# Splitting the expert weights: whole raw loads ahead of the halves' place, over eight tiles, in place of three staging buffers

## The chip, the cores and the metric

The kernel runs on one core of a Trainium2 chip. The metric is the device time of one execution in microseconds; a time of several runs is their median.

## The reference

Two things are computed one after the other. A recurrence of 64 steps over a state of 64 x 512, each step a fourth-order Runge-Kutta step whose four stages each hold one product with a 512 x 512 coupling matrix; and a mixture-of-experts FFN over the 4096 rows that the recurrence leaves.

```python
def _derivative(q, p, drive, coupling, bias):
    i_couple = jnp.tanh(q) @ coupling.T
    dq = q - q ** 3 / 3.0 - p + drive + i_couple + bias
    dp = EPSILON * (q + ALPHA - BETA * p)
...
yg = xf @ shared_gw.T
y, g = jnp.split(yg, 2, axis=-1)
shared = jax.nn.silu(g) * y @ shared_dw.T
scores = jax.nn.sigmoid(xf @ gate_w.T)
_, topk_idx = jax.lax.top_k(scores + gate_bias, TOPK)
...
for e in range(N_EXPERTS):
    gu = xf @ up_w[e].T
    g_e, u_e = jnp.split(gu, 2, axis=-1)
    h = jax.nn.silu(g_e) * u_e
    out = out + h @ down_w[e].T * we[:, None]
...
x = x + (shared + out)
```

There are 8 experts with hidden width 352 and top 2 of 8; the shared FFN of width 704 is held as two more experts (numbers E and E + 1).

## The kernel before, in words

The 4096 rows are 32 tiles of 128 rows, and a tile is 2 steps of the recurrence, so 8 Runge-Kutta stages (`GS`). Every engine has a program written out by hand, with a loop over tiles and, in `tile_part`, over the stages `i` of 0 to 7; the order of the lines is the order of the engine's queue, and semaphores are the only link between engines.

*The chain of a stage.* ScalarE makes tanh of the state (L593), its fp16 high half (L595) and a square (L596). VectorE makes the low half of tanh (L791). TensorE multiplies by the coupling matrix (L1030 and L1031 with the high half, 32 products; L1035 with the low half, 16 products). In the meantime VectorE computes the rest of the derivative (L728, L741, L747, `base`) and then the new state from PSUM (L766, or L762 and L764 where a step ends, with a clamp). POOL computes the velocity of p (L502), ScalarE scales it (L601), POOL adds it (L513). Behind the state update VectorE has short operations of the step's sums (L716, L775, L779 or L783 and L785). In stage 4 it also prepares the drive of the next tile (`drive_of`, L716), which SyncE loads with L341 once stage 2 is done with the buffer.

*The FFN.* A tile's state rows are sent to the shared FFN in the next tile: TensorE does the router, the up-projections (L1054), the transposes (L1061) and the down-projections (L1068) between the stages of the chain. SyncE turns the rows round with a DMA transpose (L371) at the start of the tile, once they are complete. Rows are grouped by expert in device memory; from tile 8 (`XTILE`) on two expert slots are worked off in each tile, and what is left after the last tile is the tail.

*The weights.* TensorE multiplies fp16 halves: every fp32 weight is scaled by 2^8 and kept as a high half and a low half in SBUF. They are made in pieces of 512 columns (256 for the last of an up-projection). An expert has 9 pieces, and tiles 0 to 4 (`WTILES`) split two experts each, 18 pieces spread over the 8 stages by `PIECES_OF`: the shared ones in tile 0, two of the eight in each of tiles 1 to 4. A piece is loaded by SyncE into one of three staging buffers (`STG`), which are the buffers of the expert rows and results, unused so early; `piece_load` (L288) waits until the piece three before it has been split. ScalarE makes the high half (`piece_hi`, L298). The low half is made by VectorE from raw and high (L312), or, for the last piece of every stage, by POOL (L309), which needs the raw weights scaled first by ScalarE (L300). In the queues ScalarE's pieces stand between the velocity and the tanh of the next stage, VectorE's mostly between `base` and the state update (in stages 0, 5 and 6 the last one, `SPLIT_LATE`, stands behind the update), POOL's behind the stage's own operations. SyncE's piece loads of a tile stand behind L371:

```python
def piece_load(eng, pos, n):
    src, pp, cols, _, _ = piece(pos, n)
    b = n % STG
    split_wait(eng, pos, n - STG)
    eng.dma_start(stage_buf[b][0:pp, 0:cols], src).then_inc(s[f"w_in{b}"], 16)
```

## Time and profile before

| | us |
|---|---|
| median of 3 runs | 1426.66 |
| their range | 1425.93 to 1429.4 |
| the profiled execution | 1422.3 |
| its span, first to last instruction | 1420.6 |
| tile 0 | 49.0 |
| tiles 1 to 4 together | 191.4 |
| tiles 5 to 7 together | 108.1 |

The profile is of one execution; what lies around its span is 1.7 us. Busy time and share of the span are given per engine: TensorE (PE) 1243.0 us, 88%; VectorE (DVE) 1067.5 us, 75%; POOL 835.9 us, 59%; ScalarE (ACT) 642.1 us, 45%. The end of a tile is read as the end of VectorE's eighth state update in it. The row "PEclk" of the page gives the granted TensorE clock in tenths of full speed in 40 slices.

### The profile page before, as it was taken

The page shows a single profiled execution, that of the slowest core. Times are in us where ns is not written, and L with a number is a line of the kernel's source. Part 1 is how long each engine was busy: PE and PEld are TensorE (multiplying, and loading weights), DVE is VectorE, ACT ScalarE, POOL GpSimd, SP SyncE. Part 2 cuts the span into 40 slices and gives each one's busy share as a digit, 9 for nine tenths or more (in the row PEclk, how much of TensorE's full clock was granted, in tenths as well). Part 3 has the DMA queues.
Part 4 walks back from the last instruction along what each step waited for, and adds up shares of the span by engine and source line. Part 5 has one row for each costly group of instructions (what it writes and reads, how often), then busy time and mean ns, then how long its engine had stood idle before and what let it go on. Part 6 is the DMA issues. An engine that isn't in the chain of part 4 may idle for free.

```text
span 1420.6 us, 46000 instructions
## 1 busy us (share of the span) xinstructions
PE 1243.0 (88%) x17700; PEld 894.5 (63%) x17700; DVE 1067.5 (75%) x3036; ACT 642.1 (45%) x1684; POOL 835.9 (59%) x1006
## 2 busy tenths in 40 slices
PE   3566666777999999999999999999999999998996
PEld 3544545555767676767676767677777767655553
DVE  7679778888888888888888888888888979641111
ACT  5656555434444444444444444444444444321221
POOL 6657666656565766675757666666666566542222
PEclk8788778999999999999999999999999999999999
DMA  4333443211232434342434343333333344365654
GB/s 150 114 114 116 127 127 98 62 24 62 47 89 58 91 62 91 61 91 52 90 62 91 62 91 61 84 69 77 76 76 66 61 85 69 65 162 84 85 87 60
DMA packets 179557, 117.20 MB, mean 82 GB/s; under 512 B 136912, under 2 KB 146512, under 8 KB 179344
## 3 DMA queue, kind: packets, MB, share of 16 engines
q1 hardware_dynamic: 163216, 76.16, 24.5%
q0 software_dynamic: 16128, 38.09, 13.3%
q8 instruction: 146, 2.39, 0.7%
q14 instruction: 67, 0.55, 0.1%
HBM read 39.95 MB, written 47.00 MB: 61 GB/s over the span
## 4 chain that ended last, share of the span: by engine, by line
PE 55%; DVE 18%; issue 8%; POOL 8%; ACT 7%; DMA 2%; SPq 1%; POOLq 0%; DVEq 0%; ACTq 0%
PE ps_g L1054 13%; PE ps_u L1054 13%; PE ps_y L1068 10%; PE ps_rk L1030 6%; PE ps_rk L1035 6%; PE ps_rk L1031 5%; POOL expert_rows L529 2%; ACT tanh L593 2%; DVE tanh L741 2%; DVE th L791 2%; PE ps_t L1061 2%; ACT th L595 2%; POOL vel L502 2%; DVE q L766 2%; DVE tanh L728 1%
## 5 line engine op out<-in xcount | busy, mean ns | idle before, releaser
L1030 PE MATMUL ps_rk<-th,cw 128*128 128x64 f16 x4096 | 292.2, 198 | 128.8 <-ACT th L595 118.6
L1030 PEld LDWEIGHTS ps_rk<-th,cw 128*128 128x128 f16 x4096 | 271.4, 101 | 149.6 <-ACT th L595 125.1
L1068 PE MATMUL ps_y<-w,ht 128*128 (+3 forms) x1224 | 290.6, 383 | 1.7 <-DVE ht L934 1.6
L1031 PE MATMUL ps_rk<-th,cw 128*128 128x64 f16 x4096 | 292.0, 198 | 0.0
L593 ACT ACTIVATE tanh<-q 128x256 f32<-128x256 f32 x257 | 99.3, 386 | 387.9 <-DVE q L766 254.8
L1054 PE MATMUL ps_g<-w,x_t 128*128 x864 | 263.8, 318 | 12.1 <-DMA x_t<-expert_rows 6.1
L1031 PEld LDWEIGHTS ps_rk<-th,cw 128*128 128x128 f16 x4096 | 266.7, 101 | 6.2
L1054 PE MATMUL ps_u<-w,x_t 128*128 x864 | 263.4, 317 | 0.0
L502 POOL TENSOR_TENSOR vel<-q,p 128x256 f32<-128x256 f32 x256 | 224.4, 876 | 57.1 <-DVE q L766 41.3
L513 POOL TENSOR_TENSOR p<-p,vel 128x256 f32<-128x256 f32 x192 | 143.1, 746 | 189.4 <-DVE base L747 110.7
L1054 PE MATMUL ps_g<-w,qp 128*128 128x352 f16 x768 | 235.0, 319 | 0.0
L1054 PE MATMUL ps_u<-w,qp 128*128 128x352 f16 x768 | 234.4, 318 | 0.0
L547 POOL DMA_INDIRECT result<-y,tok x72 | 114.9, 1596 | 126.4 <-ACT y L637 95.8
L1068 PEld LDWEIGHTS ps_y<-w,ht 128*128 128x128 f16 (+1 forms) x1224 | 113.3, 99 | 120.4 <-issue 7.4
L601 ACT ACTIVATE vel<-vel 128x256 f32<-128x256 f32 x256 | 106.0, 414 | 159.7 <-POOL vel L502 159.7
L1035 PE MATMUL ps_rk<-th,cw 128*128 128x64 f16 x4096 | 174.9, 199 | 0.2 <-DVE th L791 0.2
L791 DVE SCALAR_TENSOR_TENSOR th<-tanh,th 128x256 f16<-128x256 f32 x256 | 108.4, 424 | 63.1 <-ACT tanh L596 60.0
L930 DVE SCALAR_TENSOR_TENSOR hid<-ps_u,hid 128x352 f32<-128x352 f32 x136 | 70.5, 518 | 113.0 <-ACT hid L616 113.0
L1035 PEld LDWEIGHTS ps_rk<-th,cw 128*128 128x128 f16 x4096 | 149.9, 102 | 0.5 <-DVE th L791 0.3
L616 ACT ACTIVATE hid<-ps_g 128x352 f32<-128x352 f32 x136 | 62.3, 458 | 139.2 <-PE ps_u L1054 139.2
L1054 PEld LDWEIGHTS ps_g<-w,x_t 128*128 128x128 f16 x864 | 85.8, 99 | 57.0 <-issue 14.7
L500 POOL TENSOR_TENSOR ref<-q,drv 128x256 f32<-128x256 f32 x64 | 56.9, 888 | 107.2 <-DVE q L764 101.7
(141 smaller groups left out, 2254.6 us busy)
## 6 DMA issues: line engine op xcount, KB each, us to landing
result<-res SPq DMA_DIRECT2D x33, 256.0 KB, 2.0
drv<-in_drive SPq DMA_DIRECT2D x64, 128.0 KB, 2.1
res<-in_rows SPq DMA_DIRECT2D x32, 256.0 KB, 3.3
x_t<-in_up SPq DMA_DIRECT2D x30, 256.0 KB, 2.8
y<-in_up SPq DMA_DIRECT2D x20, 256.0 KB, 2.9
x_t<-in_down SPq DMA_DIRECT2D x10, 256.0 KB, 2.5
y<-in_down SPq DMA_DIRECT2D x10, 256.0 KB, 2.7
x_t<-in_down SPq DMA_DIRECT2D x10, 192.0 KB, 2.5
```

Of the source, the lines that this page charges most:

```text
L502: tt(vel[:], q[k][:], p[k][:], ALU.subtract).then_inc(s["v_rdy"], 1)
L513: tt(p[k + 1][:], p[0][:], vel[:], ALU.add).then_inc(s["p_rdy"], 1)
L547: pool.indirect_dma_start(out=out[:, :], out_offset=bass.IndirectOffsetOnAxis(ap=tok[pos.xjobs(x) % TAGS][:, 0:1], axis=0), in_=y[pos.xjob ...
L593: act.activation(tanh, src[:], ACT.Tanh).then_inc(s["tanh_rdy"], 1)
L601: act.activation(vel[:], vel[:], ACT.Copy, scale=STEP[k] * EPS * BETA).then_inc(s["w_rdy"], 1)
L791: stt(th[:, 1], tanh, ST, th[:, 0], ALU.mult, ALU.subtract).then_inc(s["tl_rdy"], 1)
L930: stt(hid[:], ps_u[:, 0:H], SH / (SW * SX), hid[:], ALU.mult, ALU.mult).then_inc(s["h_rdy"], 1)
L1030: mm(ps_rk[:, o], lo, th[:, 0, k], start=o == k == 0, stop=False)
L1031: mm(ps_rk[:, o], hi, th[:, 0, k], start=False, stop=False)
L1035: last = mm(ps_rk[:, o], cw[:, 0, k, o * P:(o + 1) * P], th[:, 1, k], start=False, stop=o == k == NC - 1)
L1054: last = mm(ps[:, 0:H], x[:, a, k], weights(P, b, (2 * k + half) * H, H), start=k == 0 and a == b, stop=k == NC - 1 and a == 1)
L1068: last = mm(ps_y[:], ht[0:hn, a, k], weights(hn, b, UP + k * N, N), start=first and k == 0 and a == b, stop=final and k == len(HK) - 1 and ...
```

## The change

The halves of all experts and their raw weights share one array, `arena`. An expert now has 7 pieces: one per 128 rows of the up-projection (704 columns, four of them) and three of the down-projection (512 columns). High and low half of a piece stand side by side, and the raw piece stands 3072 fp16 places (`AHEAD`) behind the place of its halves, so that the halves of a piece overwrite raw weights that have been split already. `up_load` brings an expert's up-projection in one DMA (128 x 2816, 1.44 MB), `down_load` its down-projection in three. The end of the array is also what holds the expert rows and one result buffer later.

The split goes over tiles 0 to 7: 16 pieces in stages 2 to 7 of tile 0 (the 14 of the shared experts and two more), then one piece in every stage up to stage 5 of tile 7. From tile 1 on the low half is made one stage after the high half. POOL takes the down-projection's pieces, and of the eight experts also the fourth of the up-projection. On VectorE the low halves stand ahead of the state update in tile 0, and behind it from tile 1 on; on ScalarE the scaling for POOL stands behind the tanh group from tile 1 on. `XTILE`, the tile from which expert slots are worked off, is 8 before and after.

```diff
-PIECES = [(c, min(N, UP - c), P) for c in range(0, UP, N)] + [(UP + k * N, N, HK[k][1]) for k in range(len(HK))]
-PT = 2 * len(PIECES)
 FIRST = NC + 1
-WTILES = (E + 2) // 2
-STG = 3
...
-SPLIT_LATE = (0, 5, 6)
+PIECES = [(2 * H, P)] * NC + [(N, hn) for _, hn in HK]
+PIECE_AT = [2 * sum(cols for cols, _ in PIECES[:n]) for n in range(len(PIECES))]
+W16 = 2 * WC
+AHEAD = 3 * 2 * N
+PER = len(PIECES)
+NP = (E + 2) * PER
+BY_POOL = [n % PER >= (NC if n < 2 * PER else PER // 2) for n in range(NP)]
+
+HI_AT = {}
+for n in range(NP):
+    g = (2, 2, 3, 3, 4, 4, 4, 5, 5, 5, 6, 6, 6, 7, 7, 7)[n] if n < 16 else GS + n - 16
+    HI_AT.setdefault(g, []).append(n)
+LO_AT = {g + (g >= GS): at for g, at in HI_AT.items()}
+LOAD_AT = {}
+for e in range(E):
+    g = max(1, PER * e - 3)
+    LOAD_AT[g] = (e, True)
+    LOAD_AT[g + 2] = (e, False)
+XFIRST_TILE = max(LO_AT) // GS + 1
...
-        w = sb("w", [P, E + 2, 2, WC], F16)
+        arena = sb("arena", [P, (E + 2) * W16 + AHEAD], F16)
+        w = arena[:, 0:(E + 2) * W16].rearrange("p (e c) -> p e c", c=W16)
+        late = [arena[:, (E + 2) * W16 + i * 2 * N:(E + 2) * W16 + (i + 1) * 2 * N] for i in range(3)]
...
+        def piece(n):
+
+            e, k = divmod(n, PER)
+            cols, pp = PIECES[k]
+            at = e * W16 + PIECE_AT[k]
+            raw = arena[0:pp, at + AHEAD:at + AHEAD + 2 * cols].bitcast(F32)
+            return raw, arena[0:pp, at:at + cols], arena[0:pp, at + cols:at + 2 * cols]
+
+        def up_load(eng, e):
+
+            at = e * W16 + AHEAD
+            eng.dma_start(arena[:, at:at + 2 * UP].bitcast(F32), up[e - 2 if e >= 2 else E + e]).then_inc(s[f"w_up{e}"], 16)
...
+        def split_until(eng, n):
+
+            eng.wait_ge(s["w_lo"], FIRST + n - sum(BY_POOL[:n]))
+            if sum(BY_POOL[:n]):
+                eng.wait_ge(s["w_lo_pool"], sum(BY_POOL[:n]))
+
+        def piece_hi(eng, n):
+            raw, hi, _ = piece(n)
+            e, k = divmod(n, PER)
+            if k == 0:
+                eng.wait_ge(s[f"w_up{e}"], 16)
+            if k == NC:
+                eng.wait_ge(s[f"w_down{e}"], 16 * len(HK))
+            split_until(eng, max(n - 1, 0))
+            eng.activation(hi, raw, ACT.Copy, scale=SW).then_inc(s["w_hi"], 1)
...
+            for e in range(2):
+                up_load(sp, e)
+                down_load(sp, e)
+
             sp.wait_ge(s["zeroed"], 1)
...
                 for i in range(GS):
-                    if weights:
-                        for n in PIECES_AT[i]:
-                            piece_load(sp, pos, n)
+                    if pos.tiles(GS, 0, i) in LOAD_AT:
+                        e, is_up = LOAD_AT[pos.tiles(GS, 0, i)]
+                        (up_load if is_up else down_load)(sp, e + 2)
...
-                    if weights:
-                        for n in PIECES_AT[i]:
-                            piece_hi(act, pos, n)
+                    for n in HI_AT.get(pos.tiles(GS, 0, i), ()):
+                        piece_hi(act, n)
+                        if pos.tile == 0 and BY_POOL[n]:
+                            piece_scaled(act, n)
                     if chain:
                         tanh_of(pos, i + 1)
+                        for n in HI_AT.get(pos.tiles(GS, 0, i), ()):
+                            if pos.tile > 0 and BY_POOL[n]:
+                                piece_scaled(act, n)
...
-                    if weights and i in SPLIT_LATE:
-                        piece_lo(dve, pos, [n for n in PIECES_AT[i] if not BY_POOL[n]][-1])
+                    if pos.tile > 0:
+                        for n in LO_AT.get(pos.tiles(GS, 0, i), ()):
+                            if not BY_POOL[n]:
+                                piece_lo(dve, n)
```

How the rows of the queues move is shown at three places. On ScalarE, stage 0 of tile 1, before (L601 scales the velocity, L298 is a high half, L300 the scaling for POOL, L593 the tanh of the next state):

```order
L601 ACTIVATE vel<-vel 128x256
L298 ACTIVATE w<-x_t 128x512
L298 ACTIVATE w<-y 128x512
L298 ACTIVATE w<-x_t 128x512
L300 ACTIVATE x_t<-x_t 128x512
L593 ACTIVATE tanh<-q 128x256
```

and with the change (L612 is the velocity, L306 a high half, L604 the tanh):

```order
L612 ACTIVATE vel<-vel 128x256
L306 ACTIVATE arena<-arena 128x704
L604 ACTIVATE tanh<-q 128x256
L606 ACTIVATE th<-tanh 128x256
L607 ACTIVATE tanh<-q 128x256
```

Three high halves and a scaling ahead of tanh have become one high half. On VectorE, stages 6 and 7 of tile 1, before (L312 is a low half, L791 the low half of tanh, L747 `base`, L762 and L764 the state update):

```order
L312 SCALAR_TENSOR_TENSOR w<-x_t,w 128x256
L791 SCALAR_TENSOR_TENSOR th<-tanh,th 128x256
L725 SCALAR_TENSOR_TENSOR q<-q 128x256
L728 SCALAR_TENSOR_TENSOR tanh<-tanh,q 128x256
L741 SCALAR_TENSOR_TENSOR tanh<-tanh,q 128x256
L747 SCALAR_TENSOR_TENSOR base<-p,tanh 128x256
L312 SCALAR_TENSOR_TENSOR w<-y,w 128x512
L762 SCALAR_TENSOR_TENSOR base<-ps_rk,base 128x256
L764 TENSOR_SCALAR q<-base 128x256
L783 SCALAR_TENSOR_TENSOR p<-p,vel 128x256
L785 TENSOR_SCALAR p<-p 128x256
L791 SCALAR_TENSOR_TENSOR th<-tanh,th 128x256
```

and with the change (L320 is a low half, L806 the low half of tanh, L777 and L779 the state update):

```order
L320 SCALAR_TENSOR_TENSOR arena<-arena 128x704
L806 SCALAR_TENSOR_TENSOR th<-tanh,th 128x256
L740 SCALAR_TENSOR_TENSOR q<-q 128x256
L743 SCALAR_TENSOR_TENSOR tanh<-tanh,q 128x256
L756 SCALAR_TENSOR_TENSOR tanh<-tanh,q 128x256
L762 SCALAR_TENSOR_TENSOR base<-p,tanh 128x256
L777 SCALAR_TENSOR_TENSOR base<-ps_rk,base 128x256
L779 TENSOR_SCALAR q<-base 128x256
L798 SCALAR_TENSOR_TENSOR p<-p,vel 128x256
L800 TENSOR_SCALAR p<-p 128x256
L320 SCALAR_TENSOR_TENSOR arena<-arena 128x704
L806 SCALAR_TENSOR_TENSOR th<-tanh,th 128x256
```

The low half that stood between `base` and the state update now stands behind the update, ahead of the low half of tanh. On SyncE, the first loads after the constants, before (L332 and L335 are stores, L292 a piece):

```order
L332 DMA result<-res 128x512
L335 DMA expert_rows<-io 128x521
L292 DMA x_t<-in_up 128x512
L292 DMA y<-in_up 128x512
L292 DMA x_t<-in_up 128x512 x2
L292 DMA y<-in_up 128x512
L292 DMA x_t<-in_up 128x256
L292 DMA x_t<-in_down 128x512
L292 DMA y<-in_down 128x512
L292 DMA x_t<-in_down 96x512
```

and with the change (L283 an up-projection, L289 pieces of a down-projection, L352 the drive load):

```order
L283 DMA arena<-in_up 128x2816
L289 DMA arena<-in_down 128x512 x2
L289 DMA arena<-in_down 96x512
L283 DMA arena<-in_up 128x2816
L289 DMA arena<-in_down 128x512 x2
L289 DMA arena<-in_down 96x512
L343 DMA result<-res 128x512
L346 DMA expert_rows<-io 128x521
L283 DMA arena<-in_up 128x2816
L289 DMA arena<-in_down 128x512 x2
L289 DMA arena<-in_down 96x512
L352 DMA drv<-in_drive 128x256
```

Both shared experts are asked for ahead of the stores, the first of the eight experts behind them and ahead of the drive.

## Rows read from the trace of the kernel before

**Rows 1.** The page: busy time of each engine over the span.
```profile
PE 1243.0 (88%) x17700; PEld 894.5 (63%) x17700; DVE 1067.5 (75%) x3036; ACT 642.1 (45%) x1684; POOL 835.9 (59%) x1006
```

**Rows 2.** Table of stretches, one per tile (tiles 0, 5, 6, 7).
```profile
core 0: us, PE busy (x) PEld busy (x) DVE busy (x) ACT busy (x) POOL busy (x), PEclk, DMA share, GB/s
0.00:49.00 49.00, 19.71 (x384) 18.52 (x384) 36.06 (x76) 29.31 (x67) 33.55 (x86) 0.83 0.44 136
...
240.40:277.40 37.00, 27.13 (x472) 21.33 (x472) 28.82 (x87) 14.82 (x41) 23.62 (x29) 0.90 0.19 59
277.40:313.30 35.90, 26.85 (x472) 21.14 (x472) 29.67 (x91) 14.41 (x43) 18.85 (x24) 0.90 0.12 31
313.30:348.50 35.20, 26.11 (x472) 20.26 (x472) 29.17 (x88) 14.44 (x40) 22.55 (x28) 0.95 0.26 62
```

**Rows 3.** Waits in tile 2: total us, times, longest.
```profile
ACT w L298 <- DMA x_t<-in_up: 4.8, 2, 4.6
```

**Rows 4.** Timeline (start, us, engine; idle before), start of tile 2: SyncE, ScalarE, VectorE.
```profile
98.20 1.26 SPq L371 DMA_TRANSPOSE io<-qp  x1
99.51 0.58 SPq L292 DMA_DIRECT2D x_t<-in_up  x1
...
97.84 0.42 ACT L601 ACTIVATE vel<-vel 128x256 f32<-128x256 f32 x1 [0.46 <-POOL vel L502]
102.90 0.63 ACT L298 ACTIVATE w<-x_t 128x512 f16<-128x512 f32 x1 [4.64 <-DMA x_t<-in_up]
...
103.57 0.69 DVE L312 SCALAR_TENSOR_TENSOR w<-x_t,w 128x512 f16<-128x512 f32 x1 [4.52 <-ACT w L298]
```

**Rows 5.** Groups by shape, 8 to 240.4 us: the pieces.
```profile
line engine op names shapes xcount | busy us, mean ns | idle before us <-releasers
...
L298 ACT ACTIVATE w<-x_t 128x512 f16<-128x512 f32 x40 | 24.3, 620 | 21.9 <-DMA x_t<-in_up 20.1 <-DMA x_t<-in_down 1.4
...
L312 DVE SCALAR_TENSOR_TENSOR w<-x_t,w 128x512 f16<-128x512 f32 x25 | 20.9, 836 | 22.7 <-ACT w L298 22.6
L309 POOL TENSOR_TENSOR w<-y,w 128x512 f16<-128x512 f32 x15 | 19.8, 1320 | 7.9 <-ACT y L300 7.8
...
L312 DVE SCALAR_TENSOR_TENSOR w<-y,w 128x512 f16<-128x512 f32 x15 | 11.3, 753 | 0.5 <-ACT w L298 0.5
...
L298 ACT ACTIVATE w<-x_t 128x256 f16<-128x256 f32 x10 | 4.0, 403 | 0.0
```

**Rows 6.** Timeline of one stage of tile 6: three engines; waits of the whole tile.
```profile
299.70 0.41 DVE L766 SCALAR_TENSOR_TENSOR q<-ps_rk,base 128x256 f32<-128x256 f32 x1
...
301.26 0.42 DVE L791 SCALAR_TENSOR_TENSOR th<-tanh,th 128x256 f16<-128x256 f32 x1 [0.26 <-ACT tanh L596]
...
302.85 0.42 DVE L747 SCALAR_TENSOR_TENSOR base<-p,tanh 128x256 f32<-128x256 f32 x1
...
303.51 0.41 DVE L766 SCALAR_TENSOR_TENSOR q<-ps_rk,base 128x256 f32<-128x256 f32 x1
...
300.15 0.39 ACT L593 ACTIVATE tanh<-q 128x256 f32<-128x256 f32 x1 [1.54 <-DVE q L766]
...
298.69 0.72 POOL L513 TENSOR_TENSOR p<-p,vel 128x256 f32<-128x256 f32 x1 [0.53 <-ACT vel L601]
...
ACT tanh L593 <- DVE q L766: 12.4, 6, 3.2
...
ACT tanh L593 <- DVE q L764: 5.2, 2, 3.0
```

**Rows 7.** Timeline in tile 1: POOL and VectorE behind a state update.
```profile
80.51 1.15 POOL L309 TENSOR_TENSOR w<-y,w 128x512 f16<-128x512 f32 x1 [0.83 <-ACT y L300]
...
80.82 1.12 DVE L716 SCALAR_TENSOR_TENSOR drv<-drv,bias_sb 128x256 f32<-128x256 f32 x1
```

**Rows 8.** DMA: a stretch of the table, and landing of the drive loads (L341).
```profile
0.00:20.00 20.00, 5.55 (x98) 5.27 (x99) 12.10 (x25) 10.87 (x24) 11.15 (x62) 1.00 0.56 178
...
DMA to landing us min/median/max: 1.9/2.1/4.2
```

More of the change, by code:

```diff
@@ L194, in build @@
         res = sb("res", [P, N])
-        x_t = [sb(f"x_t{i}", [P, 2 * NC, P], F16) for i in range(2)]
-        y = [sb(f"y{i}", [P, N]) for i in range(2)]
+        x_t = [late[i].rearrange("p (c t) -> p c t", t=P) for i in range(2)]
+        y = [late[2].bitcast(F32), sb("y1", [P, N])]
         ident = sb("ident", [P, P])
@@ L241, in build @@
         s = {n: ctx.enter_context(nc.semaphore(n)) for n in names}
[L242 to L243 removed]
+        first_buf = [half.bitcast(F32) for half in late]
         def all_sent(eng, groups):
@@ L397, in result_out, with tile_part @@
                 sp.dma_start(out[r0:r0 + P, :], res[:]).then_inc(s["stored"], 16)
-            def tile_part(pos, chain, weights, ffn, experts, last=False):
+            def tile_part(pos, chain, ffn, experts, last=False):
                 if ffn:
@@ L549, in add_result, with tile_part @@
                     in_=y[pos.xjobs(x) % 2][:], in_offset=None, compute_op=ALU.add).then_inc(s["y_free"], 16)
-            def tile_part(pos, chain, weights, before):
+            def tile_part(pos, chain, before):
                 for i in range(GS):
@@ L637, in weighted, with tile_part @@
                 act.activation(y[slot % 2][:], ps_y[:], ACT.Identity, scale=ws[slot % TAGS]).then_inc(s["y_rdy"], 1)
-            def tile_part(pos, chain, weights, ffn, experts, before):
+            def tile_part(pos, chain, ffn, experts, before):
                 for i in range(GS):
@@ L939, in shared_out, with tile_part @@
                 stt(res[:], ps_y[:], 1.0 / (SW * SH), res[:], ALU.mult, ALU.add).then_inc(s["res_rdy"], 1)
-            def tile_part(pos, chain, weights, ffn, experts, before, more):
+            def tile_part(pos, chain, ffn, experts, before, more):
                 g, table = route_of(pos.tile) or (0, ROUTE_LAST)
@@ L958, in tile_part @@
                         routing(g, table[i][2])
-                    if weights:
-                        for n in [n for n in PIECES_AT[i] if not BY_POOL[n]][:-1 if i in SPLIT_LATE else None]:
-                            piece_lo(dve, pos, n)
+                    if pos.tile == 0:
+                        for n in LO_AT.get(i, ()):
+                            if not BY_POOL[n]:
+                                piece_lo(dve, n)
                     if ffn and i == 6:
@@ L975, in tile_part @@
                         hidden(pos, i // 2)
-                    if weights and i in SPLIT_LATE:
-                        piece_lo(dve, pos, [n for n in PIECES_AT[i] if not BY_POOL[n]][-1])
+                    if pos.tile > 0:
+                        for n in LO_AT.get(pos.tiles(GS, 0, i), ()):
+                            if not BY_POOL[n]:
+                                piece_lo(dve, n)
                     if before and i == 0:
```

102 lines of the change are left out of this document (39 added, 63 removed), and 2 rows, old and new, of the table names.

## The prediction

> **What bounds the kernel now.** I read the table of stretches first, cut at every eighth state update on VectorE, so that one row is one tile [rows 2]. Tile 0 takes 49.0 us. Tiles 1 to 4, which carry weight pieces, end at 240.4: 191.4 us, or 47.9 each. Tiles 5, 6 and 7 do the same chain and shared FFN without pieces and take 37.0, 35.9 and 35.2, on average 36.0. From tile 8 on the expert slots load TensorE, which over the span is 88% busy [rows 1], and the change touches nothing there. A tile with pieces is thus 11.9 us dearer than a bare one. The question is how much of 4 x 11.9 = 47.6 us comes back, and what the same work costs where it stands now.
>
> Two things make up the 11.9 us. The first is a wait for a DMA: in tile 2 ScalarE waits 4.8 us for in_up [rows 3]. The timeline shows why. SyncE issues the tile's first piece load only behind the transpose of the state rows (L371), at 99.51; by the time it has landed and ScalarE starts at 102.90, ScalarE has been idle 4.64 us, and VectorE's low half at 103.57 still stands before the state update [rows 4]. Tiles 1 to 4 all begin like this: 4 x 4.6 = 18 us. The second is the pieces themselves: 47.6 - 18 = 29 us for 72 pieces, 0.4 us each. They are exposed because two or three high halves stand before tanh on ScalarE, and most low halves before the state update on VectorE.
>
> **What the change does, part by part.** The same elements are split, in 70 pieces in place of 90. By row a high half costs ScalarE 0.62 us at 512 columns and 0.40 at 256, a low half costs POOL 1.32 [rows 5], 1.15 undisturbed [rows 7], and VectorE 0.69 undisturbed [rows 4], 0.75 and 0.84 on average [rows 5]. No row has 704 columns. Drawn on in a straight line (with VectorE's 0.41 and POOL's 0.72 at 256 columns [rows 6]) they are estimates of 0.78 us on ScalarE, 0.90 on VectorE and 1.5 on POOL; for VectorE the bounds are 0.75, the 512-column mean, and 1.15, the stretched 0.84 times 704/512. I take 0.9, since most of its places are free of POOL's pieces.
>
> *Loads.* They wait for no buffer, and those of experts 1 to 7 are issued nine to eleven stages ahead of their first piece. The 18 us of DMA waits go. What is late next at a tile's start is the state chain itself.
>
> *Tiles 1 to 7 without pieces*: 7 x 36.0 = 252 us, against 348.5 - 49.0 = 299.5 now [rows 2].
>
> *22 pieces on VectorE in tiles 1 to 7.* They stand behind the state update and ahead of the residual of tanh (L791). Its input comes 1.15 us after the update (300.11 to 301.26), and VectorE waits 0.26 us for it in the stage shown [rows 6]; in the eight stages of tile 6, of which the rows show one, the work ahead of it ends 0.3 to 1.1 us after the update. So between nothing and 0.8 us of the 0.9 are hidden, and the rest is paid wherever VectorE sets the stage, as here: base (L747) ends 3.2 us after the update and the next update follows with no wait for TensorE. Stage by stage I get 0.8, 0, 0.6, 0.6, 0.9, 0.65, 0.4 and 0.1 us, for the stage that begins with this update; the second is free because TensorE's up-projection sets it. The 22 pieces fall on them two to three times each, which sums to 11.6 us. The ends are 0 and 22 x 0.9 = 20.
>
> *32 pieces on POOL.* The rescaling on ScalarE (as long as a high half, 0.6 to 0.8) now stands before the velocity and delays it by about 0.6 us. In the stage shown POOL ended at 299.41, 0.7 us ahead of the update at 300.11 [rows 6]. With 0.6 of delay and a piece of 1.15 to 1.5 it runs 1.1 to 1.4 us past it. There VectorE's short operation behind the update waits: at 80.82 L716 took 1.12 us, where 0.41 is usual, while POOL was in the piece of 80.51 and then in the next operation [rows 7]. Stages in which TensorE sets the end or POOL is done early pay nothing; I take 0.7 us behind stage 2, 1.1 behind stage 4, 0.2 behind stage 5 and 0.1 behind stage 3, together 8.6 us. The ends are 0 and 32 x 0.7 = 22.
>
> *High halves on ScalarE* I cost at nothing: in tile 6 it waits 12.4 + 5.2 = 17.6 us for the update ahead of tanh, 1.54 in the stage shown, and there is room for 0.62 to 0.78 [rows 6]. If the velocity is late as well the cover is about gone in stages 4 and 5, and 0.3 us would be paid there.
>
> *Together* 252 + 11.6 + 8.6 = 272.2 us for tiles 1 to 7, 38.9 each, which is 27.3 us less than now.
>
> *Tile 0* gets worse. It splits 16 pieces with 10,112 columns, where it had 18 with 8,704, and in six stages in place of eight. Stage 0 loses a low half before the update and falls from 14.2 to 13.4; stage 1 takes 4.1, a bare stage at the lower clock. In stages 2 and 3 two low halves stand between base (3.2 us, as above) and the update: 3.3 + 2 x 0.9 + 0.5 = 5.6, and 6.0 with the clamp. In stage 4 the update comes after 4.1, but ScalarE is free of the velocity only 2.3 us into it (98.26 against the tile's start at 95.9 [rows 4]) and then has six operations of 0.62: tanh starts 6.0 us in, 2 us late. Stage 5 inherits these 2 us, reaches base after 5, and puts three low halves (2.7) before the update (0.4): 8.4 with 0.3 of waiting for the high halves. Stage 6 takes 4.7. Stage 7 has a tanh that is 0.8 late, a velocity held up by POOL's pieces of stage 6, and a high half that waits for POOL: 8.0. The sum is 54.3, so 5.3 us are lost. The ends are 49 and 60: nothing lost, and twice that.
>
> *Total*: 27.3 - 5.3 = 22.0 us gained. The profiled execution took 1422.3 us, 4.4 less than the median of the runs, and would take 1400.3; for the median I forecast 1426.7 - 22.0, about **1405 us**.
>
> *A rule against the rows.* VectorE's piece and POOL's velocity now start together behind the update. The rows show both kinds of meeting: L716 at 1.12 us, and 512-column low halves that average 0.75 to 0.84, so far less than 0.69 plus one POOL operation [rows 5, 7]. By them I add next to nothing. If either had to wait out the other, each of the 22 pieces would pay POOL's 0.72 [rows 6], 16 us, and the sum would be 1421. The Trainium skill (SBUF — State Buffer, section SBUF: two separate sides) says that a VectorE operation with two SBUF inputs and a GpSimd operation take a shared port pair as an exclusive lock for the whole instruction; by that rule 1421 would be right, and it is the third rival.
>
> **The rivals.**
> *First, the pieces hide fully.* For it: in tile 6 VectorE is busy for 29.7 of 35.9 us, POOL for 18.9, ScalarE for 14.4 [rows 2], and 3.1 low halves add under 3 us to VectorE. Against it: its idle time comes in small parts, and in the stage shown it is busy back to back up to the update. Tiles 1 to 7 would take 252 + 5 us, tile 0 51: 40.5 gained, 1386.
> *Second, slower: the big loads hold up the drive load.* SyncE issues both shared experts and expert 0 at once, 3 x (1.44 + 0.72) = 6.5 MB, ahead of the next tile's drive. VectorE needs that drive in stage 4, near 31 us by the sum above, with the whole chain behind it. Now the drive lands in 2.1 us, 4.2 at most; in the first 20 us the DMA engines moved 178 GB/s at a busy share of 0.56, so 318 if full [rows 8]. At 318, with the loads from 7 us on, all is through at 27 and nothing waits. At 178 it is 43: 12 us lost, 1417. It comes out slower once more than 26 us are lost, below about 130 GB/s (through at 57 us); at 115 it would be 32 lost against 22 gained, 1437. Against it: the low share says that requests were missing, not engines. The Trainium skill (DMA: Bandwidth & Descriptors, section Queues, rings and completion order) has each ring consumed in order, which is what would put the drive behind the weights; only the rate decides what it costs.
> *Third, POOL and VectorE exclude each other*, as above: 1421.
> *Fourth, no gain.* ScalarE's high half now waits until all low halves up to two pieces back are done, POOL's among them, and tanh is queued behind it. The gain is used up if the 54 pieces cost 0.8 us each, against 0.37 in my sum and 0.4 in the trace of before: 1428.
>
> **How the numbers follow.** Forecast 0.58, first rival 0.18, third 0.12, fourth 0.06, slower 0.06. The range leaves out the last two and the far side of the first: 1387 to 1422. A difference under 0.3% (4.3 us) can't be told from none here. Faster by more are the forecast, the first and the third: 0.88; within it the fourth, 0.06; slower 0.06.
>
> **What would show it.** Cut at the same eighth updates, tiles 1 to 7 take 38 to 40 us each; tile 0 about 54, with its sixth and eighth stages near 8; tile 8 and later change by under 1 us each. ScalarE no longer waits for in_up or in_down. VectorE's 704-column low halves have a median near 0.9 us. The short operation behind the update takes over 1 us where POOL's piece runs past it. It is wrong if tiles 1 to 7 stay above 42, if the drive lands after more than 8 us with VectorE waiting for it, or if tile 0 passes 60.

## The result and the profile after

| | before | after |
|---|---|---|
| median, us | 1428.03 (4 runs, 1425.93 to 1431.81) | 1404.43 (4 runs, 1395.25 to 1410.15) |
| profiled execution, its span | 1422.3, 1420.6 | 1402.56, 1400.8 |
| tile 0 | 49.0 | 55.9 |
| tiles 1 to 4 | 191.4 | 152.9 |
| tiles 5 to 7 | 108.1 | 119.6 |
| tiles 8 to 31 | 886.1 | 886.4 |
| behind tile 31 | 185.9 | 186.1 |

The ratio is 0.9863, with a 95% interval of 0.9817 to 0.9909: faster by 1.4%, and the forecast of 1405 holds. The interval stands for 13 to 26 us. The spans differ by 19.8 us, all of it in tiles 0 to 7: 27.1 us are gained in tiles 1 to 7, 6.9 lost in tile 0 and 0.5 lost behind them.

The page of the changed kernel (it answers to [rows 1]; the third row from the end is the granted clock in tenths, the last two the busy share and the rate of the DMA engines, 35 us to a slice):

```profile
span 1400.8 us, 45974 instructions
## 1 busy us (share of the span) xinstructions
PE 1235.7 (88%) x17700; PEld 885.1 (63%) x17700; DVE 1070.3 (76%) x3018; ACT 638.5 (46%) x1662; POOL 839.7 (60%) x1004
## 2 busy tenths in 40 slices
...
PEclk9898999899999999999999999999999999999999
DMA  9122234112433333333434343334333334365554
GB/s 309 61 94 67 99 130 125 41 47 62 78 78 59 81 59 93 60 83 57 84 60 91 62 90 55 93 62 91 64 78 77 78 66 64 79 157 84 84 84 61
```

The busy time of the engines hardly differs from before: the gain is idle time. The first DMA slice is nearly full, at 309 GB/s. That is the block of first loads.

The table of stretches, cut at the eighth update, answers to [rows 2]: tile 0, tile 1, tile 6, and tiles 1 to 7 in one row.

```profile
core 0: us, PE busy (x) PEld busy (x) DVE busy (x) ACT busy (x) POOL busy (x), PEclk, DMA share, GB/s
0.00:55.90 55.90, 21.04 (x384) 19.80 (x384) 38.70 (x76) 29.08 (x64) 31.27 (x84) 0.95 0.59 196
55.90:92.30 36.40, 27.59 (x468) 21.09 (x468) 29.74 (x66) 22.78 (x53) 24.22 (x28) 0.89 0.29 90
...
246.60:288.50 41.90, 29.90 (x472) 22.16 (x472) 36.65 (x95) 22.23 (x56) 26.94 (x30) 0.85 0.15 44
55.90:328.30 272.40, 196.42 (x3300) 147.84 (x3300) 238.44 (x613) 153.35 (x376) 189.34 (x212) 0.89 0.28 88
```

Tiles 1 to 7 take 36.5, 39.2, 39.2, 38.0, 37.9, 41.9 and 39.7 us. Tile 6 is the dearest.

How far can such lengths be trusted? e1 and e11 below edit nothing in tiles 1 to 7, and these take 271.6 and 271.4 us there against 272.4. Tiles 8 to 31, which no edit touches, take between 880.8 and 894.5 us over all profiled runs. So a difference of about 1 us in tiles 1 to 7 says nothing, and the total of a single run can be several us off for reasons behind tile 7.

ScalarE's waits in tiles 1 to 7 (total us, times, longest) answer to [rows 3]:

```profile
engine line waited for: us in total, times, longest us
ACT tanh L604 <- DVE q L781: 49.0, 37, 2.9
...
ACT vel L612 <- POOL vel L513: 24.6, 23, 2.6
...
ACT arena L306 <- DVE arena L320: 1.0, 4, 0.3
```

No wait for in_up or in_down is left. A high half waits for earlier low halves 1.0 us in all.

The pieces by shape in tiles 1 to 7, for [rows 5]:

```profile
line engine op names shapes xcount | busy us, mean ns | idle before us <-releasers
...
L320 DVE SCALAR_TENSOR_TENSOR arena<-arena 128x704 f16<-128x704 f32 x22 | 25.0, 1135 | 0.0
...
L317 POOL TENSOR_TENSOR arena<-arena 128x704 f16<-128x704 f32 x8 | 12.5, 1564 | 0.0
...
L306 ACT ACTIVATE arena<-arena 128x704 f16<-128x704 f32 x30 | 23.4, 780 | 1.0 <-DVE arena L320 1.0
```

ScalarE's 780 ns and POOL's 1564 are as estimated (0.78, 1.5). VectorE's 1135 is not: the estimate was 0.90.

### The profile page after: what moved, and what is told of

It is laid out like the page before. It is cut to its first block, busy times and chain, and to the rows that moved or that the text cites. A ratio compares the mean times of both kernels' runs of the same rounds, so it can differ in the third digit from the quotient of the medians.

```text
span 1400.8 us, 45974 instructions
## 1 busy us (share of the span) xinstructions
PE 1235.7 (88%) x17700; PEld 885.1 (63%) x17700; DVE 1070.3 (76%) x3018; ACT 638.5 (46%) x1662; POOL 839.7 (60%) x1004
## 3 DMA queue, kind: packets, MB, share of 16 engines
q0 software_dynamic: 16128, 38.09, 13.6%
## 4 chain that ended last, share of the span: by engine, by line
PE 58%; DVE 21%; POOL 7%; issue 6%; ACT 5%; DMA 1%; SPq 0%; POOLq 0%; DVEq 0%; ACTq 0%
PE ps_g L1072 14%; PE ps_u L1072 14%; PE ps_y L1086 10%; PE ps_rk L1048 6%; PE ps_rk L1053 6%; PE ps_rk L1049 6%; POOL expert_rows L540 2%; DVE tanh L756 2%; DVE th L806 2%; ACT tanh L604 2%; DVE q L781 2%; PE ps_t L1079 2%; DVE tanh L743 2%; DVE arena L320 2%; ACT th L606 2%
## 5 line engine op out<-in xcount | busy, mean ns | idle before, releaser
L1048 PE MATMUL ps_rk<-th,cw 128*128 128x64 f16 x4096 | 285.4, 196 | 116.7 <-ACT th L606 105.2
L1048 PEld LDWEIGHTS ps_rk<-th,cw 128*128 128x128 f16 x4096 | 265.3, 100 | 136.2 <-ACT th L606 107.8
L1086 PE MATMUL ps_y<-arena,ht 128*128 (+3 forms) x1224 | 292.6, 385 | 1.7 <-DVE ht L949 1.6
L604 ACT ACTIVATE tanh<-q 128x256 f32<-128x256 f32 x257 | 99.6, 388 | 411.8 <-DVE q L781 273.8
L1049 PE MATMUL ps_rk<-th,cw 128*128 128x64 f16 x4096 | 285.2, 196 | 0.0
L1072 PE MATMUL ps_g<-arena 128*128 x864 | 262.9, 317 | 13.3 <-DMA arena<-expert_rows 6.9
L1049 PEld LDWEIGHTS ps_rk<-th,cw 128*128 128x128 f16 x4096 | 260.1, 100 | 6.5
L1072 PE MATMUL ps_u<-arena 128*128 x864 | 262.5, 317 | 0.0
L1072 PE MATMUL ps_g<-arena,qp 128*128 128x352 f16 x768 | 235.3, 319 | 0.0
L1072 PE MATMUL ps_u<-arena,qp 128*128 128x352 f16 x768 | 234.9, 318 | 0.0
L1086 PEld LDWEIGHTS ps_y<-arena,ht 128*128 128x128 f16 (+1 forms) x1224 | 113.9, 99 | 121.7 <-issue 9.7
L1053 PE MATMUL ps_rk<-th,cw 128*128 128x64 f16 x4096 | 171.5, 198 | 3.0 <-DVE th L806 2.7
L612 ACT ACTIVATE vel<-vel 128x256 f32<-128x256 f32 x256 | 105.9, 414 | 143.1 <-POOL vel L513 143.0
L1053 PEld LDWEIGHTS ps_rk<-th,cw 128*128 128x128 f16 x4096 | 146.4, 101 | 4.2 <-DVE th L806 4.2
L806 DVE SCALAR_TENSOR_TENSOR th<-tanh,th 128x256 f16<-128x256 f32 x256 | 108.1, 422 | 52.3 <-ACT tanh L607 49.7
L1072 PEld LDWEIGHTS ps_g<-arena 128*128 128x128 f16 x864 | 85.6, 99 | 57.8 <-issue 16.0
L781 DVE SCALAR_TENSOR_TENSOR q<-ps_rk,base 128x256 f32<-128x256 f32 x192 | 80.3, 418 | 53.4 <-PE ps_rk L1053 52.1
```

The lines of the kernel that those rows point to most:

```text
L604: act.activation(tanh, src[:], ACT.Tanh).then_inc(s["tanh_rdy"], 1)
L612: act.activation(vel[:], vel[:], ACT.Copy, scale=STEP[k] * EPS * BETA).then_inc(s["w_rdy"], 1)
L781: stt(q[k + 1][:], ps_rk[:], STEP[k] / (SW * ST), base[:], ALU.mult, ALU.add).then_inc(s["q_rdy"], 1)
L806: stt(th[:, 1], tanh, ST, th[:, 0], ALU.mult, ALU.subtract).then_inc(s["tl_rdy"], 1)
L1048: mm(ps_rk[:, o], lo, th[:, 0, k], start=o == k == 0, stop=False)
L1049: mm(ps_rk[:, o], hi, th[:, 0, k], start=False, stop=False)
```

## The experiments

Tile lengths are cut as above and come from one profiled execution per label. A label with one run has no interval; its tile lengths are what is read from it. The diffs are against the changed kernel unless another is named.

### Bare tiles, and each kind of piece alone

These three kernels leave out pieces from the 17th on, so their expert products use other weights; they serve for their time alone.

```diff
+SKIP = [n >= 16 for n in range(NP)]                    # e2_bare
+SKIP = [n >= 16 and not BY_POOL[n] for n in range(NP)] # e3_no_dve
+SKIP = [n >= 16 and BY_POOL[n] for n in range(NP)]     # e4_no_pool
 for n in range(NP):
+    if SKIP[n]:
+        continue
```

**e2_bare.** 

> The changed kernel without the 54 pieces from the 17th on (no high half, rescaling or low half in tiles 1 to 7; all loads stay; the expert products read the first shared expert's halves instead). Theory: tiles 1 to 7 take 252 us, 36.0 each, as tiles 5 to 7 did before, so the pieces cost 20 us of the 272.4 measured with the change. Rival (pieces nearly hidden, the tiles are slower for another reason such as the big loads or the clock): 265 us or more. Tile 0 stays at about 55.9 in both.

**e3_no_dve.** 

> As e2_bare, but only VectorE's 22 pieces of tiles 1 to 7 are left out (with their high halves); POOL's 32 stay. Theory by my sum: 252 + 8.6 = 261 us for tiles 1 to 7. Rival (POOL's pieces are the dear ones, since each holds up VectorE past the update): 266 or more. Other rival (POOL's pieces cost nothing alone, only meeting VectorE's): 253.

**e4_no_pool.** 

> As e2_bare, but only POOL's 32 pieces of tiles 1 to 7 are left out; VectorE's 22 stay. Theory by my sum: 252 + 11.6 = 264 us for tiles 1 to 7. Where VectorE's piece meets POOL's velocity it is stretched from 0.88 to 1.24 us, and without POOL's pieces this should remain, so up to 22 x 0.35 = 8 us more, 270, if the stretching is what costs. Rival (VectorE's pieces hide in its idle time): 255.

Their tiles 1 to 7 in the table of stretches, in this order (columns as above):

```profile
54.80:302.10 247.30, 184.31 (x3300) 142.07 (x3300) 202.47 (x592) 102.13 (x290) 142.68 (x180) 0.93 0.32 97
```

```profile
55.40:317.00 261.60, 192.65 (x3300) 149.28 (x3300) 216.64 (x591) 138.02 (x354) 181.84 (x212) 0.88 0.29 92
```

```profile
54.50:315.40 260.90, 191.28 (x3300) 147.02 (x3300) 223.60 (x614) 117.22 (x312) 149.60 (x180) 0.90 0.30 92
```

Bare tiles take 247.3 us, POOL's pieces alone make it 261.7, VectorE's alone 260.9, both 272.4. The runs took 1385.59, 1383.67 and 1391.49 us in all. So 54 pieces cost 25.1 us, 0.46 each: POOL's 32 cost 11.5 (with VectorE's there) to 14.4 (alone), VectorE's 22 cost 10.7 to 13.6.

The second row says more. With POOL's pieces alone VectorE runs the same instructions (591 against 592), and its busy time is 216.64 against 202.47 us. Its own instructions became 14.2 us longer, the tiles 14.4, and its idle time is the same: 44.8 us bare, 45.0 here. So on VectorE's side what POOL's pieces cost is the stretching of VectorE. Added up by line it is 5.5 us in the sums and the drive behind the update, 3.8 in the routing, 1.7 in the rest of the derivative and 1.7 in the state updates. Whether every stretched instruction is paid in full is not shown.

The granted TensorE clock also fell, from 0.93 to 0.88, and TensorE's busy time rose by 8.3 us. VectorE's waits for its products before the state update (L798 in these kernels) grew by only 2.2 us; e2 first, then e3:

```profile
DVE q L798 <- PE ps_rk L1070: 14.8, 11, 3.4
DVE q L798 <- PE ps_rk L1070: 17.0, 17, 2.3
```

In e4 VectorE's busy time is 21.1 us above the bare one and the tiles are 13.6 longer, so 7.5 us of it are hidden.

### Which part of the change brought the gain

In the kernel before, SyncE's piece loads of stage 0 were issued ahead of the transpose (e5), its low halves were all put behind the update as in the changed kernel (e9), and both (e10).

```diff
             def tile_part(pos, chain, weights, ffn, experts, last=False):
+                if weights:                                 # e5, e10
+                    for n in PIECES_AT[0]:
+                        piece_load(sp, pos, n)
                 if ffn:
                     rows_of_state(pos)
...
-                    if weights:
+                    if weights and i:                       # e5, e10
                         for n in PIECES_AT[i]:
                             piece_load(sp, pos, n)
...
-                    if weights:                             # e9, e10: ahead of next_state
-                        for n in [n for n in PIECES_AT[i] if not BY_POOL[n]][:-1 if i in SPLIT_LATE else None]:
-                            piece_lo(dve, pos, n)
...
-                    if weights and i in SPLIT_LATE:         # behind next_state
-                        piece_lo(dve, pos, [n for n in PIECES_AT[i] if not BY_POOL[n]][-1])
+                    if weights:
+                        for n in [n for n in PIECES_AT[i] if not BY_POOL[n]]:
+                            piece_lo(dve, pos, n)
```

**e5_before_loads_first.** 

> The kernel before with one move on SyncE: the loads of a tile's first three pieces stand ahead of the transpose of the state rows (L371). Theory (the 4.6 us at each start of tiles 1 to 4 are the load behind the transpose): ScalarE's wait for in_up there is gone or under 1 us, the first stage of tiles 1 to 4 falls from 8.3 to 9.1 us to 4.5 to 5.5, and tiles 1 to 4 take 175 us in place of 191.4. Rival (the staging buffers are not free earlier, so the load waits for the split of the last pieces in its place): under 5 us gained, 187 or more.

**e9_before_lo_late.** 

> The kernel before with all of VectorE's low halves behind the state update and ahead of the residual of tanh, as the change has them from tile 1 on; pieces, buffers and loads as before. Theory (part of the gain is this place, since VectorE idles 0.3 to 0.8 us there): tiles 1 to 4 gain 0.3 us per stage, 10 us, 182, and tile 0 about 2. Rival (the staging buffers come free later, so loads and high halves are late and eat it up): no change or slower, 190 or more.

**e10_before_both.** 

> The kernel before with both moves, loads first and low halves behind the update: three staging buffers and tiles 0 to 4 stay. Theory: the two gains add up to 25 us in tiles 1 to 4 (166), with tile 0 near 48, so this is within 5 us of the changed kernel or better, about 1400; whole loads and eight tiles are then not what the gain needs. Rival (the buffers bind, and only whole loads free them): 1415 or more.

| | tile 0 | tiles 1 to 4 | tiles 5 to 7 | us |
|---|---|---|---|---|
| before | 49.0 | 191.4 | 108.1 | 1425.51 (13 runs) |
| e5 | 48.9 | 173.8 | 107.8 | 1412.35 (1 run) |
| e9 | 52.1 | 198.8 | 108.7 | 1434.16 (1 run) |
| e10 | 51.3 | 183.7 | 107.0 | 1418.36 (10 runs) |

e5 alone takes 17.9 us off tiles 1 to 7 (299.5 to 281.6); the prediction had 18 for this term. The first stages of tiles 1 to 4 take 34.7 us together before, 18.1 in e5 and 16.6 with the change. The time of e5's one run is only 13.2 us below before; its tiles 8 to 31 took 893.5 us against 886.1. At the start of its tile 2 the load goes out ahead of the transpose (SyncE), and ScalarE takes the first high half at once (compare [rows 4]):

```profile
91.57 0.33 SPq L292 DMA_DIRECT2D x_t<-in_up  x1
93.96 1.83 SPq L371 DMA_TRANSPOSE io<-qp  x1
...
93.60 0.42 ACT L604 ACTIVATE vel<-vel 128x256 f32<-128x256 f32 x1 [0.46 <-POOL vel L505]
93.92 0.61 ACT L298 ACTIVATE w<-x_t 128x512 f16<-128x512 f32 x1
```

With e5 the 72 pieces cost 281.6 - 247.3 = 34.3 us, 0.48 each, against 0.46 in the changed kernel. Those are about the same price for a piece. The other 9.2 us that the changed kernel gains in tiles 1 to 7 fit with 54 larger pieces standing there and not 72, but no run changes their number alone: their place, and the 9.4 us that ScalarE still waits for loads in e5, are in the 9.2 as well. 17.9 + 9.2 - 6.9 (tile 0) = 20.2, and less the 0.5 behind tile 7 this is the 19.8 us by which the spans differ.

Late low halves are a loss where there are staging buffers, though both texts above expected a gain. e10 is 9.1 us dearer than e5 in tiles 1 to 7 (290.7), its ratio to before 0.9957 (0.9935 to 0.9979), and e9 8.0 dearer than before. A later low half frees its buffer later, and the load behind it starts later. ScalarE's waits for loads in e10, tiles 1 to 4:

```profile
ACT w L298 <- DMA y<-in_up: 12.9, 9, 2.3
ACT w L298 <- DMA x_t<-in_down: 8.0, 7, 1.5
ACT w L298 <- DMA x_t<-in_up: 3.5, 4, 1.7
...
ACT w L298 <- DMA y<-in_down: 2.4, 3, 1.3
```

They sum to 26.8 us, where the same four are 9.4 in e5 and 28.5 before. In the changed kernel no load waits for a low half of this kind, so this price is not there. Whether the place behind the update gains anything over the one ahead of it was not tried in the changed kernel.

### Where the low half stands

```diff
-                    if pos.tile > 0:
-                        for n in LO_AT.get(pos.tiles(GS, 0, i), ()):
-                            if not BY_POOL[n]:
-                                piece_lo(dve, n)
...
                     if chain:
                         tanh_rest(pos, i)
+                    if pos.tile > 0:
+                        for n in LO_AT.get(pos.tiles(GS, 0, i), ()):
+                            if not BY_POOL[n]:
+                                piece_lo(dve, n)
```

**e6_lo_after_tanh.** 

> The changed kernel with VectorE's low halves of tiles 1 to 7 behind the residual of tanh in place of ahead of it. POOL's velocity is over by then, so if the stretching (mean 1.14 us, 0.88 where POOL is not running) is the meeting with POOL, their mean falls to 0.9 to 1.0. The idle 0.3 to 0.8 us ahead of the residual are then unused. Theory by my sum: the two about cancel, tiles 1 to 7 take 270 to 276 us (272.4 with the change). Rival (the stretching cost its full 0.26 x 22 and the idle time hid nothing): 267. Other rival (TensorE waited for the residual): 268 or less, with TensorE's waits for L806 gone.

One run, 1406.85 us; tiles 1 to 7 take 277.8, 5.4 more than 272.4 and above that text's range. The wait that had covered part of the low half is there again (7.2 us, 15 times in the changed kernel):

```profile
DVE th L806 <- ACT tanh L607: 15.6, 34, 0.8
```

That is 8.4 us more of waiting, 0.38 for each of the 22 pieces. The stretching did not go away: 11 low halves still start within a POOL operation, and their mean is 1.04 us, not 0.9 to 1.0, which gives back 2.1 us. So the wait for tanh does hide part of a low half that stands ahead of it, as read from [rows 6], and hides more than the stretching costs.

### Kinds of piece by stage, and tile 0

```diff
-BY_POOL = [n % PER >= (NC if n < 2 * PER else PER // 2) for n in range(NP)]
+BY_POOL = [n % PER >= NC if n < 16 else (n - 15) % GS in (1, 2, 3, 7) for n in range(NP)]   # e7, e8
...
-                    if pos.tile == 0:                          # e8, ahead of next_state
-                        for n in LO_AT.get(i, ()):
-                            if not BY_POOL[n]:
-                                piece_lo(dve, n)
...
-                    if pos.tile > 0:                           # e8, behind it
+                    if True:
                         for n in LO_AT.get(pos.tiles(GS, 0, i), ()):
```

**e7_kinds_by_stage.** 

> The changed kernel, but from the 17th piece on the stage decides who makes the low half: POOL in stages 1, 2, 3 and 7, VectorE in 0, 4, 5 and 6, in place of the piece's place in its expert. By my costs per stage (VectorE 0 behind the up-projection, 0.65 and 0.4 and 0.1; POOL 0.7 and 0.1 and else nothing) the pieces cost 14 us, against 25 measured by leaving them out (my sum for the change had 20): tiles 1 to 7 take 265 us. Rival (what costs is the piece, not its place): 272 or more.

**e8_tile0_lo_late.** 

> As e7_kinds_by_stage, and in tile 0 too VectorE's low halves stand behind the state update. Theory: in the five stages of tile 0 with such pieces 0.3 to 0.8 us hide ahead of the residual of tanh, but a third high half in a stage now waits for a low half behind the update: 2 us gained, tile 0 at 53 to 54. Rival: the wait of the high half gives back more, tile 0 at 57 or more.

e7: 1400.97 us (1395.99 to 1406.95, 4 runs), ratio to before 0.9845 (0.9785 to 0.9905); tiles 1 to 7 take 271.8, which is no gain over 272.4, where the text above expected 265. VectorE has 27 pieces in place of 22, and 24 of them start within a POOL operation (below). e8: 1401.03 us (4 runs), 0.9839 (0.978 to 0.9898). Tile 0 takes 53.9 against 55.5 in e7, but tiles 1 to 7 take 274.7: what was put off out of stage 7 of tile 0 makes tile 1 last 39.2 where e7 has 37.0.

```diff
+            sp.wait_ge(s["consts_in"], 32)                     # e1
             for e in range(2):
                 up_load(sp, e)
                 down_load(sp, e)
+            for e in (6, 7):                                   # e11: experts 4 and 5, once more
+                at = e * W16 + AHEAD
+                for _ in range(1):
+                    sp.dma_start(arena[:, at:at + 2 * UP].bitcast(F32), up[e - 2]).then_inc(s["extra"], 16)
+                for k, (h0, hn) in enumerate(HK):
+                    sp.dma_start(piece(e * PER + NC + k)[0], down[e - 2, h0:h0 + hn, :]).then_inc(s["extra"], 16)
```

**e1_consts_first.** 

> The changed kernel, but SyncE waits for bias and gate bias to land before it issues the shared experts' loads. Theory (the 5.1 MB behind the small constants in the same DMA queues delay them: VectorE's first operation that needs them began at 8.28 us and at 7.20 before): it begins at about 7.2 again, stage 0 of tile 0 ends at 13.4 to 13.6 instead of 14.5, nothing else moves, the total is 1 us less than the changed kernel. Rival (the first update is late for another reason, such as the loads' issue time on SyncE): stage 0 stays at 14.5, or tile 0 gets longer because the loads land 2 us later.

e1: 1406.61 us (1398.0 to 1406.98, 6 runs), ratio to before 0.9872 (0.9841 to 0.9903). Stage 0 of tile 0 is 13.8 against 14.5, tile 0 55.1 against 55.9. The whole kernel does not show it. In the changed kernel VectorE waits 3.52 us for a constant that was issued 1.4 us ahead of the first big load; in e1 this is 2.76. But the eight other labels that keep the changed kernel's order there have waits of 2.86 to 3.49 and a stage 0 of 13.9 to 14.5 us, and before has 2.45 and 14.2. e1 lies just below the eight, so an effect of up to 0.7 us may be there, and it is not shown. Two rows of the changed kernel:

```profile
DMA to landing us min/median/max: 2.0/2.2/7.4
...
8.28 0.17 DVE L717 TENSOR_SCALAR bias_sb<-bias_sb 128x4 f32<-128x4 f32 x1 [3.52 <-DMA gb<-in_gate_bias]
```

The first of these rows is the landing of the drive loads (L352): 7.4 us for the one of tile 1, which is issued at 24.8 behind the big loads and lands at 32.2. VectorE takes it at 34.14, without a wait. There were 2 us to spare.

**e11_loads_twice.** 

> The changed kernel with 4.3 MB more to load at the start: experts 4 and 5 are also brought once between the shared experts and the stores. This is a dose for the second rival of the prediction (big loads ahead of the drive). With the change 6.5 MB were through at 29.9 us, 266 GB/s, and the drive issued at 24.8 landed at 32.2, about 2 us before VectorE needed it. Theory (the queues are in order, so the drive lands when the loads ahead have): 10.8 MB are through at 46 us, the drive lands at 46 to 48, VectorE waits for it 12 to 14 us in stage 4 of tile 0 and tile 0 takes 67 to 70 us. Rival (a later small load slips past the big ones): tile 0 stays at 56.

One run, 1407.94 us. Tile 0 takes 62.0, 6.1 more, less than that text's theory and more than its rival. Two stretches of the table (the last two columns are the DMA engines' share and rate), and VectorE's wait for the drive:

```profile
0.00:20.00 20.00, 5.48 (x137) 5.23 (x138) 11.19 (x25) 8.36 (x20) 10.21 (x62) 1.00 0.89 291
20.00:49.00 29.00, 7.87 (x158) 7.12 (x154) 17.00 (x34) 12.37 (x27) 12.28 (x14) 0.64 0.93 322
...
32.61 0.41 DVE L789 SCALAR_TENSOR_TENSOR q<-ps_rk,base 128x256 f32<-128x256 f32 x1
43.31 0.43 DVE L739 SCALAR_TENSOR_TENSOR drv<-drv,bias_sb 128x256 f32<-128x256 f32 x1 [10.29 <-DMA drv<-in_drive]
```

With 10.8 MB in place of 6.5 MB the drive lands at 43.3, which is 286 GB/s from the first issue at 5.5, and VectorE waits 10.3 us for it. The sixth stage grows by 7.3 (8.63 to 15.95), less than the wait; ScalarE, which was late there, may make up for it meanwhile, but that was not tried. The second rival's mechanism is real; at 6.5 MB it stops 2 us short.

### Who goes first, VectorE's piece or POOL's velocity

In the trace of the changed kernel (start, us, engine) a low half meets a running velocity in tile 1, and in tile 2 starts ahead of one:

```profile
87.51 0.41 DVE L794 SCALAR_TENSOR_TENSOR q<-q,drv 128x256 f32<-128x256 f32 x1
87.84 1.41 DVE L320 SCALAR_TENSOR_TENSOR arena<-arena 128x704 f16<-128x704 f32 x1
89.17 0.41 DVE L806 SCALAR_TENSOR_TENSOR th<-tanh,th 128x256 f16<-128x256 f32 x1
...
87.67 0.83 POOL L513 TENSOR_TENSOR vel<-q,p 128x256 f32<-128x256 f32 x1 [0.56 <-DVE q L781]
...
93.30 0.88 DVE L320 SCALAR_TENSOR_TENSOR arena<-arena 128x704 f16<-128x704 f32 x1
...
93.46 1.31 POOL L513 TENSOR_TENSOR vel<-q,p 128x256 f32<-128x256 f32 x1 [0.23 <-DVE p L800]
```

The velocity that began at 87.67 ends at 88.50; the low half, begun at 87.84, ends at 89.25, 0.75 us behind it. Of the 22 low halves in tiles 1 to 7, 13 start within a tensor operation of POOL, 12 of them within a velocity, and each ends 745 to 750 ns after it, whatever was left of it: ten take 1.41 us and three 0.98. The nine others take 0.88. Where the low half is first, it is undisturbed and the velocity takes 1.31 in place of 0.73; this occurs six times, and the velocity ends 584 to 588 ns after the low half. Of e7's 27 low halves 24 are stretched so, by 0.53 us.

```diff
                 p_ready(pool, pos, i)
+                for n in LO_AT.get(g - 1, ()):      # on top of e7
+                    if n >= 16 and not BY_POOL[n]:
+                        pool.wait_ge(s["w_lo"], FIRST + n + 1 - sum(BY_POOL[:n + 1]))
                 tt(vel[:], q[k][:], p[k][:], ALU.subtract).then_inc(s["v_rdy"], 1)
```

**e12_velocity_behind_low.** 

> On top of the kernel with kinds by stage, POOL's velocity (L513) waits until VectorE's low half of the stage before is done, in tiles 1 to 7, so that the two never run together. In that kernel's profile, as in the changed kernel's, a low half that starts while a velocity runs ends 0.75 us after it: 1.41 us for 704 columns and 1.21 for 512, against 0.88 and 0.69 undisturbed, 24 of 27 times. Both theories expect 0.88 and 0.69 for all 27 now, 24 x 0.53 = 12.7 us less on VectorE, and a velocity that ends 0.9 us later (low half's start + 0.88 + 0.73, against start + 0.66). Theory (the stretch is paid because VectorE sets these stages, and POOL has room): tiles 1 to 7 fall from 271.8 to 262 to 266, median near 1394. Rival (the lock only shares out one wait; the late velocity delays ScalarE's product with it, p on POOL and base behind it): tiles 1 to 7 stay at 270 or rise, by up to 24 x 0.9 = 22 us, median 1400 to 1420, and ScalarE's wait for POOL's velocity rises from 21 us to over 30.

```profile
87.91 0.89 DVE L320 SCALAR_TENSOR_TENSOR arena<-arena 128x704 f16<-128x704 f32 x1
...
88.97 0.73 POOL L516 TENSOR_TENSOR vel<-q,p 128x256 f32<-128x256 f32 x1 [1.65 <-DVE arena L320]
...
POOL vel L516 <- DVE arena L320: 39.8, 24, 2.3
ACT vel L615 <- POOL vel L516: 32.3, 43, 2.6
```

The low halves are undisturbed (0.88 and 0.68 us in 23 of 27), the velocity is 0.73, and it ends 1.8 us after the low half's start. Tiles 1 to 7 take 270.5 against 271.8, the median is 1403.28 (4 runs, 1397.63 to 1404.52), ratio to before 0.9848 (0.9809 to 0.9887). ScalarE's wait for the velocity rises from 21.1 to 32.3 us. This is the rival's outcome: 10.6 us off VectorE's pieces (their busy time is 23.5 against 34.1 us) bring 1.3, hardly more than the spread between unedited tiles, because the same time is then waited out on POOL and behind it. The two tables of stretches, e7 and then e12, agree:

```profile
55.50:327.30 271.80, 195.55 (x3300) 150.52 (x3300) 243.02 (x618) 152.82 (x371) 184.47 (x207) 0.88 0.29 88
55.50:326.00 270.50, 192.06 (x3300) 146.94 (x3300) 236.99 (x619) 153.96 (x371) 176.16 (x207) 0.90 0.29 89
```

All of VectorE's work is only 6.0 us shorter (its state updates alone became 3.5 us longer), and it waits 16.7 us for TensorE's products in place of 12.7. What the kernel would take with no exclusion at all was not tried, since nothing here removes it.

e1, e7, e8 and e12 have medians of 1400.97 to 1406.61 and the changed kernel 1404.43; their intervals overlap. No version is shown to be faster than the change.

## Why the prediction was right, and where two of its steps were not

**The total, and the DMA waits.** 1405 was forecast, 1404.43 measured. That they agree within 1 us is chance: the four runs lie between 1395.25 and 1410.15, and the forecast gain of 22.0 us compares with 23.6 between the medians and 19.8 between the spans. The term of 18 us for the loads is shown by e5: 17.9. Tile 0 gives back 6.9 us, where the sum had 5.3. Of the signs that were named, the drive (7.4 us to landing, no wait) and tile 0 (55.9) kept within their limits; single tiles take 36.5 to 41.9 us in place of 38 to 40, and the median of the 704-column low halves is 0.98 us in place of 0.9.

**Tiles 1 to 7: 272.2 forecast, 272.4 measured, by luck: two errors of 5 us cancel.** "Tiles 1 to 7 without pieces: 7 x 36.0 = 252": e2 has 247.3. Its tiles 5 to 7 take 107.9 us, against 108.1 before; its tiles 1 to 4 take 34.1 to 35.7 each. From tile 2 on all run the same 472 products with 87 to 92 instructions on VectorE, so it is not less work; what differs most is the granted clock. Tiles 3 and 5 of e2:

```profile
124.00:158.50 34.50, 24.77 (x472) 18.88 (x472) 29.56 (x88) 14.44 (x40) 22.59 (x28) 1.00 0.38 127
194.20:230.60 36.40, 27.33 (x472) 21.39 (x472) 29.15 (x87) 14.44 (x40) 22.57 (x28) 0.90 0.41 138
```

The clock is not all of it: tiles 2 and 7 both have 0.95 and take 34.1 and 35.2. The pieces were to cost 11.6 + 8.6 = 20.2 and cost 25.1. (With the costs by stage as stated, and the pieces counted on the stages, the two terms are 11.3 and 8.4.)

**"22 pieces on VectorE": 11.6 forecast, 10.7 to 13.6 measured.** The 0.9 us each was the duration only of the undisturbed nine; the mean was 1.14. The cover was sized well: the sum hides 19.8 - 11.6 = 8.2 us, and e4 has 7.5.

**"32 pieces on POOL": 8.6 forecast, 11.5 to 14.4 measured.** This is the mis-sized term. The mechanism is the forecast one, VectorE's operations behind the update taking longer while POOL is in its piece; but I counted one short operation in four kinds of stage. e3 shows 14.2 us, spread over the sums, the drive, the routing, the derivative and the state updates.

**"A rule against the rows" is the step that failed.** The means of 0.75 and 0.84 us [rows 5] were taken as evidence against one operation waiting out the other. A mean hides it. In the trace of before (8 to 240.4 us) 13 of the 25 low halves from x_t start within a POOL operation and average 0.98 us; the other 12 take 0.68 to 0.69. Ten of the 13 end 547 to 553 ns behind POOL's operation, like this one, which ends at 109.93 behind 109.38:

```profile
108.80 1.13 DVE L312 SCALAR_TENSOR_TENSOR w<-x_t,w 128x512 f16<-128x512 f32 x1
...
108.65 0.73 POOL L518 TENSOR_TENSOR ref<-ref,drv 128x256 f32<-128x256 f32 x1
```

The exclusion was there already. What kept it from costing the third rival's 16 us is the count and what is left of the velocity: 13 of 22 meet it, for 0.53 or 0.10 us, 5.6 us in sum and not 22 x 0.72. The Trainium skill (SBUF — State Buffer, section SBUF: two separate sides) has this as an exclusive lock for the whole instruction; the trace agrees, except that 0.13 of the low half's 0.88 us lies within the velocity's time.

**Tile 0: 54.3 forecast, 55.9 measured.** The stages were 14.5, 4.2, 5.8, 5.6, 4.2, 8.6, 5.0 and 8.0, against 13.4, 4.1, 5.6, 6.0, 4.1, 8.4, 4.7 and 8.0. The sixth and eighth are where the sum put them. 1.1 of the 1.6 us is stage 0, whose cause stays open: no other profiled run reached 13.4 either (13.6 to 14.8 us over all of them), and e1 allows for at most 0.7 us of delay by the big loads.

**The other rivals.** Pieces that hide fully (1386) are excluded by e2: bare tiles are 25.1 us shorter. The drive load came within 2 us of costing something, at 243 GB/s from 5.5 to 32.2 us, far from the 130 at which the change would be slower. The Trainium skill (DMA: Bandwidth & Descriptors, section Queues, rings and completion order) has a ring consumed in order; the landings of 7.4 us here and 14.2 in e11 agree. The fourth, ScalarE's high half waiting for low halves, was 1.0 us. Tiles 8 to 31 changed by 0.3 us in sum.

## To carry to other kernels

Look first at where a queue issues a load relative to an unrelated wait of the same queue: in tiles 1 to 7 one group of loads moved ahead of a transpose gave 17.9 us, and the whole change gives 27.1 there, less 6.9 in tile 0. Price a piece of work by its effect on other engines' instructions too: the busy time of an engine that runs the same instructions in both traces shows it directly. Do not count on getting that time back by changing who goes first. Do not read a mean as evidence against a wait that hits half of the instances; split it by what the other engine was doing at the start.
